# Mixture of experts on one core: the up product two experts behind the down product, with four buffers for the parts of z

## The chip, the cores and the metric

The kernel runs on 1 core of a Trainium2 chip. A core has TensorE for matrix products (PE in the profile, and PEld for its weight loads), VectorE (DVE), ScalarE (ACT), GpSimd (POOL) and SyncE (SP, which issues the DMAs). Each works through its own list of instructions in order and waits on semaphores that the others raise. The metric is the device time of one launch in microseconds (us), lower is better.

## The reference

The model makes tokens of 64 images, joins text tokens to them, applies one attention layer and then one mixture of experts. Only the last part is touched:

```python
def _L0_ffn_ref(x, w1, b1, w2, b2, down_w, down_b, up_w, gamma, beta):
    # x: (64, 273, 192); 8 experts, 192 -> 256 -> 192, the best 2 of 8 per token
    logits = _gelu(x @ w1 + b1) @ w2 + b2
    routing = jax.nn.softmax(logits, axis=-1)
    topv, topi = jax.lax.top_k(routing, TOP_K)
    sparse = jnp.sum(jax.nn.one_hot(topi, E, dtype=routing.dtype) * topv[..., None], axis=-2)
    sparse = sparse / (jnp.sum(sparse, axis=-1, keepdims=True) + EPS)
    z = _gelu(jnp.einsum('bsh,ehd->bsed', x, down_w) + down_b)
    expert_out = jnp.einsum('bsed,edh->bseh', z, up_w)
    moe_out = jnp.einsum('bseh,bse->bsh', expert_out, sparse)
    return _layer_norm(x + moe_out, gamma, beta)
h = h + _L0_ffn_ref(_layernorm(h, axis=-1), ...)
```

## The kernel before

Tokenizing and attention run first, in some 2620 us; `mix_experts` has the rest. It cuts the 17472 tokens into 39 tiles of 448 (4 blocks of 112 tokens) and computes all 8 experts for every tile. Products need more precision than one pass gives, so both factors are split into a high part (the upper bits) and a low part (the rest).

The work is a pipeline written out by hand. Each engine runs `step` once per tile; a step works on several tiles at once: `next` (load, statistics and `normalise` of the coming tile), `front` (transposes, routing network and gates), `experts` (the tile whose experts are computed) and `end` (the tile that is finished). Steps 0 to 3 and the last three are unrolled; the 17 pairs between are a hardware loop. Inside a step a Python loop over the iterations e = 0 to 7, one per expert, sets every engine's order:

- TensorE: `down(e)`, 10 matmuls into `m_hid`; in some iterations a piece of `front` (u = 0, 1, 2 transposes, 3 and 4 the routing network); then `up(e-1)`, 24 matmuls of the parts of z into `m_up_ps`. The up product of expert 7 falls into iteration 0 of the next step.
- ScalarE: `gelu(e)` makes `m_z` from `m_hid`, `high_z(e)` copies the high part to `m_zh`. Then pieces of `front`: copies of the transposes to `m_xT` in iterations 0 and 1, `high_x` in 2, the exponential of the gates in 5.
- VectorE: `split_z(e)` (`m_z_top`, the upper bits, line 40, then half of the low part `m_zl`, line 1524), then `sums(e-1)`, which adds the gated up product to `m_acc` (line 1552). Behind these come, by iteration: 0 `final_statistics` of the end tile (`m_fst`, `m_fmv`), 1 `split_x` (`m_x_top`, `m_x_st`), 2 `final_normalise` (`m_y`), 3 `statistics` of the next tile (`m_bst`, `m_mv`), 4 `normalise` (`m_x`, eight instructions), 5 to 7 the parts of the gates, with `m_shifted` (line 1480) the last of part 0 and `m_routing` (line 1485) in part 1.
- GpSimd: `low_z(e)`, the other half of `m_zl` (line 1241), and behind it: 1 `finish` part 0 (`m_frstd`), 2 `low_x` (`m_x_st`), 3 `deviation` (`m_rstd`, for `normalise`) and `finish` part 1 (`m_y` times gamma, line 1223), 4 `finish` part 2 (`m_y` plus `m_hb`, line 1228), 6 `residual` (`m_hb`, line 1209).

The semaphore waits around the change are these. `up` waits for all three parts of z and, per half of `m_up_ps`, for the sums of the expert before, as the two banks are not doubled. `m_zh` and `m_zl` have two buffers each, by the parity of e. `split_z(e)` waits for both halves of `gelu(e)`. The exponential on ScalarE waits for `m_shifted`, and `gelu(6)` stands behind it in ScalarE's order.

Of the kernel before, what the change touches and what calls it, by code (L numbers as in the profile page):

```python
# [5 lines left out]
ALU = mybir.AluOpType  # L6
# [948 lines left out]
def mix_experts(nc, ctx, sems, sb_const, mixed, w1, b1, w2, b2, down_w, down_b, up_w, gamma, beta, out):  # L955
# [12 lines left out]
    TP, T = 112, 4  # L968
# [17 lines left out]

    raw = sb("m_raw", [128, NE * 3 * DH])
    raw_w1 = sb("m_raw_w1", [128, 3, RH])
# [44 lines left out]
    z_top = [sb(f"m_z_top{a}", [128, M2, N]) for a in range(2)]  # L1033
    z_high = [sb(f"m_zh{a}", [128, M2, N], F32R) for a in range(2)]
    z_low = [sb(f"m_zl{a}", [128, M2, N], F32R) for a in range(2)]
    acc = [sb(f"m_acc{p}", [TP, T, E]) for p in range(2)]
    y = [sb(f"m_y{p}", [TP, T, E]) for p in range(2)]

# [72 lines left out]
    N_WEIGHTS = 7  # L1111
    RAW_PARTS = [4, 4, 2]

    raw_down = raw[:].rearrange("p (n j o) -> p n j o", n=NE, j=3)
    raw_up = raw[:, 0:NE * M2 * E].rearrange("p (n m o) -> p n m o", n=NE, m=M2)
    UP = NE + 1

    def weight_split(i):


        which = 0 if i == 0 else 1 if i < UP else 2
        if which == 2:
            raw_w = raw_up[:, i - UP]
            top = w_top[i % 2][:, 0:M2 * E].rearrange("p (a o) -> p a o", a=M2)
            return which, raw_w, top, [(up_high[:, i - UP], top)], [(up_low[:, i - UP], raw_w, top)]
        raw_w, stack = (raw_down[:, i - 1], down_st[:, i - 1]) if which else (raw_w1[:], w1_st[:])
# [13 lines left out]
    with nc.Block() as block:  # L1140

        @block.sync
        def _(sp):
# [20 lines left out]
            for j, pair in enumerate(PAIRS):  # L1164
                for o, i in thirds(pair):
                    dma(raw_down[o, :, j, :], down_w[:, i, :].rearrange("n p o -> p n o"), raw_in[1])
            load((1, 0, 1))
# [4 lines left out]
            def step(st):  # L1172
                if st.next is not None and not st.first:
                    n, k, p = st.next
                    wait(sp, xn_ready, T * (n - 1))
                    wait(sp, hb_ready, n - 1)
                    load(st.next)
                if st.end is not None:
                    n, k, p = st.end
                    sp.wait_ge(final, FINAL_OPS * (n + 1))  # L1180
                    rows = dst[bass.ds(n * N, N)].rearrange("(t p) e -> p t e", p=TP)
                    dma(rows, y[p][:], stored[p])

# [5 lines left out]
        def _(pool):  # L1189
# [22 lines left out]
            def finish(tile, part):  # L1212

                n, k, p = tile
                if part == 0:
                    pool.wait_ge(fstats, 2 * T * (n + 1))
                    settled(pool, sb_const)
                    nc.gpsimd.tensor_scalar(frstd[:, :, 0], fmv[:, :, 1], LN_EPS, None, ALU.add).then_inc(final, 1)
                    pool.wait_ge(final, FINAL_OPS * n + 1)
                    nc.gpsimd.tensor_tensor(frstd[:, :, 1], frstd[:, :, 0], minus_half[:], ALU.pow).then_inc(final, 1)  # L1220
                elif part == 1:
                    pool.wait_ge(final, FINAL_OPS * n + 3)
                    nc.gpsimd.tensor_tensor(y[p][:], y[p][:], gamma_bc[:].to_broadcast([TP, T, E]), ALU.mult
                                            ).then_inc(final, 1)
                else:
                    pool.wait_ge(final, FINAL_OPS * n + 4)
                    pool.wait_ge(hb_ready, n + 1)
                    nc.gpsimd.tensor_tensor(y[p][:], y[p][:], h_beta[p][:], ALU.add).then_inc(final, 1)

# [6 lines left out]
            def low_z(e, st):  # L1236

                n, k, p = st.experts
                pool.wait_ge(z_top_ready, NE * n + e + 1)
                wait(pool, up_ready, 2 * (NE * n + e - 1))  # L1240
                nc.gpsimd.tensor_tensor(z_low[e % 2][:, 1, :], z[e % 2][:, 1, :], z_top[e % 2][:, 1, :],  # L1241
                                        ALU.subtract).then_inc(z_low_rest, 1)

            def step(st):
                for e in range(NE):
                    if st.experts is not None:
                        low_z(e, st)
# [14 lines left out]
        def _(pe):  # L1262
# [47 lines left out]
            def up(e, tile):  # L1310
# [32 lines left out]
        def _(act):  # L1343
# [72 lines left out]
        def _(dve):  # L1416
# [99 lines left out]
            def split_z(e, st):  # L1516
# [39 lines left out]
            def step(st):  # L1556
# [95 lines left out]
```

## Time and profile before

| what | value |
|---|---|
| device time, median of 3 runs (lowest, highest) | 4330.97 us (4306.4, 4346.76) |
| the profiled execution: its time, its span | 4357.2 us, 4355.5 us |
| busy share of the span: PE, PEld, DVE, ACT, POOL | 86%, 75%, 67%, 49%, 45% |
| mean granted clock of TensorE, whole span | 0.887 of full speed |

Times in the rows are microseconds from the span's start, of this one profiled execution. The mixture of experts runs from 2620 us to the end; one pair of tiles takes about 87 us there. A row of the timeline merges neighbouring instructions of one kind ("x4"), and a bracket tells how long the engine sat idle before and what released it.

### The profile page before, as it was taken

How to read it: one execution, taken by the hardware profiler on the slowest of the kernel's cores; microseconds unless marked ns; L12 is line 12 of the kernel's file. 1: busy time of each engine (PE TensorE's matmuls, PEld its weight loads, DVE VectorE, ACT ScalarE, POOL GpSimd, SP SyncE). 2: the span in 40 equal slices, each digit the busy share in tenths (PEclk: the TensorE clock that was granted, in tenths of full speed). 3: DMA queues.
4: the chain of work that ended last, by engine and by line, in shares of the span. 5: the costliest groups of instructions: out<-in, count | busy, mean ns of one | idle time of the engine just before them, and what ended most of it. 6: DMA issues, size and time to landing. Idle time of an engine off the chain costs nothing. (4 is left out here: it accounts for less than half of the span.)

```text
span 4355.5 us, 93258 instructions
## 1 busy us (share of the span) xinstructions
PE 3766.8 (86%) x30047; PEld 3271.0 (75%) x30047; DVE 2909.4 (67%) x6422; ACT 2130.8 (49%) x3646; POOL 1956.7 (45%) x1929
## 2 busy tenths in 40 slices
PE   5995888888888888888888885999899999999998
PEld 5894676777667777777776754888888888888887
DVE  3554655555655566666555546888888888888886
ACT  4662444444444444544444444555455555555554
POOL 0002544444544455554444422555455545554555
PEclk9997877877988788888777776999999999999999
DMA  6542544444544445454444422000000000000000
GB/s 151 144 134 51 61 60 54 54 54 54 69 56 54 54 57 68 54 67 58 54 54 56 57 32 62 17 17 16 16 16 16 16 16 16 16 19 13 19 13 13
DMA packets 273205, 208.14 MB, mean 48 GB/s; under 512 B 25360, under 2 KB 269296, under 8 KB 269296
## 3 DMA queue, kind: packets, MB, share of 16 engines
q1 hardware_dynamic: 271872, 194.14, 29.8%
q10 hardware_dynamic: 1008, 9.63, 0.7%
q8 instruction: 208, 3.41, 0.4%
q14 instruction: 117, 0.96, 0.1%
HBM read 85.87 MB, written 36.47 MB: 28 GB/s over the span
## 5 line engine op out<-in xcount | busy, mean ns | idle before, releaser
L934 DVE TENSOR_REDUCE a_mx<-a_sm 96x3 f32<-96x819 f32 x768 | 770.9, 1004 | 796.9 <-PE a_sm L731 774.8
L795 ACT ACTIVATE a_p<-a_st 96x819 f32<-96x819 f32 x768 | 652.8, 850 | 862.6 <-PE a_st L728 858.6
L1241 POOL TENSOR_TENSOR m_zl<-m_z,m_z_top 128x448 fp32r<-128x448 f32 x312 | 465.2, 1491 | 733.3 <-DVE m_z_top L40 733.3
L1294 PE MATMUL m_hid<-m_x_st,m_down_st 128*128 128x448 f32 x3120 | 699.8, 370 | 0.0
L728 PE MATMUL a_st<-a_qst,a_kst 98*96 98x273 bf16 x2304 | 489.4, 330 | 225.8 <-DMA a_qst<-a_mlo 132.1
L728 PE MATMUL a_sm<-a_kst,a_qst 96*96 96x273 bf16 x2304 | 574.0, 329 | 52.1 <-DVE a_mx L934 27.8
L1294 PEld LDWEIGHTS m_hid<-m_x_st,m_down_st 128*128 128x128 f32 x3120 | 568.1, 190 | 40.9
L1374 ACT CAST m_zh<-m_z_top 128x896 fp32r<-128x896 f32 x312 | 294.4, 944 | 578.6 <-DVE m_z_top L40 578.6
L1136 PE MATMUL m_up_ps<-m_up_low,m_zh 128*112 128x192 f32 x2496 | 466.8, 269 | 73.9 <-POOL m_zl L1241 72.5
L728 PEld LDWEIGHTS a_st<-a_qst,a_kst 98*96 98x96 bf16 x2304 | 288.7, 146 | 289.4 <-issue 203.8
L728 PEld LDWEIGHTS a_sm<-a_kst,a_qst 96*96 96x96 bf16 x2304 | 328.3, 143 | 206.6 <-DVE a_mx L934 116.6
L731 PE MATMUL a_sm<-neg_diag,ident_bf 96*96 96x96 bf16 (+1 forms) x2304 | 467.6, 224 | 16.5 <-issue 16.5
L636 POOL TENSOR_SCALAR_AFFINE_SELECT a_p<-a_p 96x380 f32<-96x380 f32 (+2 forms) x576 | 286.0, 527 | 431.6 <-ACT a_p L795 431.6
L1367 ACT ACTIVATE m_z<-m_hid,m_downb 128x448 f32<-128x448 f32 x624 | 384.5, 636 | 190.3 <-PE m_hid L1294 186.4
L1136 PE MATMUL m_up_ps<-m_up_high,m_zl 128*112 128x192 f32 x2496 | 455.2, 264 | 0.0
L1136 PE MATMUL m_up_ps<-m_up_high,m_zh 128*112 128x192 f32 x2496 | 454.8, 264 | 0.0
L1136 PEld LDWEIGHTS m_up_ps<-m_up_low,m_zh 128*112 128x112 f32 x2496 | 359.6, 180 | 111.5 <-DVE m_acc L1552 92.8
L623 POOL TENSOR_SCALAR a_hn<-a_hf,a_mv,a_rstd 96x64 f32<-96x64 f32 (+1 forms) x384 | 424.0, 1119 | 18.4 <-POOL a_rstd L616 18.4
L1552 DVE SCALAR_TENSOR_TENSOR m_acc<-m_up_ps,m_gates,m_acc 112x192 f32<-112x192 f32 x1092 | 382.4, 409 | 30.3 <-PE m_up_ps L1136 30.1
L708 PE MATMUL a_work<-a_p,a_vst 96*32 96x273 f32 x4608 | 370.1, 462 | 1.4 <-POOL a_p L636 1.4
L1136 PEld LDWEIGHTS m_up_ps<-m_up_high,m_zh 128*112 128x112 f32 x2496 | 351.1, 181 | 0.0
L1136 PEld LDWEIGHTS m_up_ps<-m_up_high,m_zl 128*112 128x112 f32 x2496 | 351.1, 181 | 0.0
(147 smaller groups left out, 6518.7 us busy)
## 6 DMA issues: line engine op xcount, KB each, us to landing
a_qst<-a_parts SPq DMA_DIRECT2D x384, 102.4 KB, 4.5
a_kst<-a_parts SPq DMA_DIRECT2D x384, 102.4 KB, 5.3
t_pix<-x SPq DMA_DIRECT2D x24, 1568.0 KB
m_h<-mixed_scratch SPq DMA_DIRECT2D x39, 336.0 KB, 3.3
out<-m_y SPq DMA_DIRECT2D x39, 336.0 KB, 2.9
tokens_scratch<-t_tok ACTq DMA_DIRECT2D x8, 1176.0 KB
a_hf<-tokens_scratch SPq DMA_DIRECT2D x64, 144.0 KB
a_hr<-tokens_scratch SPq DMA_DIRECT2D x64, 144.0 KB
```

What stands on the lines that cost most here:

```text
L623: last = nc.gpsimd.tensor_scalar(hn[:, t, o:o + size], h_front[r][:, t, 0:size], mv[:, t, 0:1], rstd[:, t:t + 1], ALU.subtract, ALU.mult)
L708: last = pe.matmul(wb[i * STRIP:(i + 1) * STRIP, 0:NT], v_st[r][:, t, HG * j + i, :], prob[j][:, i, t, :], start=(t == 0), stop=(t == T - 1))
L728: last = pe.matmul(bank[0:96, t, 0:NT], left[0:rows, h, t * TP:(t + 1) * TP], right[0:rows, h, 0:NT], start=True, stop=not mask)
L731: last = pe.matmul(bank[0:96, t, t * TP:t * TP + width], ident_bf[0:96, 0:96], neg_diag[0:96, 0 if t == 0 else 1, 0:width], start=False, s ...
L795: nc.scalar.activation(prob[h // HG][:, h % HG], st[0:96, :, 0:NT], ACT.Exp).then_inc(exp_done, 1)
L934: nc.vector.tensor_reduce(mx[:, :, h], sm[0:96, :, 0:NT], AX.X, ALU.max).then_inc(max_done, 1)
L1136: last = pe.matmul(o, left[a](k), right[b](k), start=(i == 0), stop=(i == len(pairs) - 1))
L1241: nc.gpsimd.tensor_tensor(z_low[e % 2][:, 1, :], z[e % 2][:, 1, :], z_top[e % 2][:, 1, :], ALU.subtract).then_inc(z_low_rest, 1)
L1294: last = pe.matmul(o, left[:, i, :], right[:, j, :], start=(i == 0), stop=(i == NL - 1))
L1367: nc.scalar.activation(z[e % 2][:, m, :], hid[M2 * (e % 2) + m][:, 0:N], ACT.Gelu, bias=down_b_sb[:, e, m:m + 1]).then_inc(z_ready, 1)
L1374: nc.scalar.copy(z_high[e % 2][:], z_top[e % 2][:]).then_inc(z_high_ready, 1)
L1552: nc.vector.scalar_tensor_tensor(acc[p][:, t, :], upb[t // 2][0:TP, (t % 2) * E:(t % 2 + 1) * E], gates[p][:, t, e:e + 1], before[:, t, 0: ...
```

## The change

`up` and `sums` follow two experts behind `down` (LAG = 2) instead of one, so the up products of experts 6 and 7 fall into iterations 0 and 1 of the next step. The high and low parts of z get four buffers each (ZB = 4), and their writers wait for the up product of four experts back. The end of a tile moves with it: `final_statistics` from iteration 0 to 1, `final_normalise` from 2 to 3, the parts of `finish` from 1, 3, 4 to 2, 4, 5. To make room, the staging buffer of the weights is cut into two halves; the down weights come in eight transfers instead of four, and `acc` and `y` live in the second half, so that they are called `m_raw` in the changed kernel.

```diff
+    LAG = 2
+    ZB = 4
-    raw = sb("m_raw", [128, NE * 3 * DH])
+    raw = [sb(f"m_raw{a}", [128, NE // 2 * 3 * DH]) for a in range(2)]
-    z_high = [sb(f"m_zh{a}", [128, M2, N], F32R) for a in range(2)]
-    z_low = [sb(f"m_zl{a}", [128, M2, N], F32R) for a in range(2)]
-    acc = [sb(f"m_acc{p}", [TP, T, E]) for p in range(2)]
-    y = [sb(f"m_y{p}", [TP, T, E]) for p in range(2)]
+    z_high = [sb(f"m_zh{a}", [128, M2, N], F32R) for a in range(ZB)]
+    z_low = [sb(f"m_zl{a}", [128, M2, N], F32R) for a in range(ZB)]
+    held = [raw[1][0:TP, a * T * E:(a + 1) * T * E].rearrange("p (t e) -> p t e", t=T) for a in range(4)]
+    acc, y = held[0:2], held[2:4]
...
-                    dma(raw_down[o, :, j, :], down_w[:, i, :].rearrange("n p o -> p n o"), raw_in[1])
+                    for a in range(2):
+                        some = down_w[a * NE // 2:(a + 1) * NE // 2, i, :]
+                        dma(raw_down[a][o, :, j, :], some.rearrange("n p o -> p n o"), raw_in[1])
...
@@ GpSimd @@
-                wait(pool, up_ready, 2 * (NE * n + e - 1))
+                wait(pool, up_ready, 2 * (NE * n + e + 1 - ZB))
-                    if st.end is not None and e in (1, 3, 4):
-                        finish(st.end, (1, 3, 4).index(e))
+                    if st.end is not None and e in (2, 4, 5):
+                        finish(st.end, (2, 4, 5).index(e))
...
@@ TensorE @@
-                    if e == 0 and st.end is not None:
-                        up(NE - 1, st.end)
-                    if e > 0 and st.experts is not None:
-                        up(e - 1, st.experts)
+                    if e < LAG and st.end is not None:
+                        up(NE + e - LAG, st.end)
+                    if e >= LAG and st.experts is not None:
+                        up(e - LAG, st.experts)
...
@@ VectorE @@
                     if st.experts is not None:
                         split_z(e, st)
-                        if e > 0:
-                            sums(e - 1, st.experts)
-                    if st.end is not None and e == 0:
-                        sums(NE - 1, st.end)
-                        final_statistics(st.end)
+                        if e >= LAG:
+                            sums(e - LAG, st.experts)
+                    if st.end is not None and e < LAG:
+                        sums(NE + e - LAG, st.end)
+                        if e == LAG - 1:
+                            final_statistics(st.end)
                     if st.front is not None and e == 1:
                         split_x(st.front)
-                    if st.end is not None and e == 2:
+                    if st.end is not None and e == 3:
                         final_normalise(st.end)
```

VectorE, iterations 0 and 1 of a step (`m_fst` is the final statistics, `m_x_top` the start of `split_x`), before:

```order
L40 TENSOR_SCALAR m_z_top<-m_z 128x896
L1524 TENSOR_TENSOR m_zl<-m_z,m_z_top 128x448
L1552 SCALAR_TENSOR_TENSOR m_acc<-m_up_ps,m_gates,m_acc 112x192 x4
L1452 BN_STATS m_fst<-m_acc 112x6 x4
L1456 BN_AGGR m_fmv<-m_fst 112x2 x4
L40 TENSOR_SCALAR m_z_top<-m_z 128x896
L1524 TENSOR_TENSOR m_zl<-m_z,m_z_top 128x448
L1552 SCALAR_TENSOR_TENSOR m_acc<-m_up_ps,m_gates,m_x 112x192 x4
L40 TENSOR_SCALAR m_x_top<-m_xT 128x1344
```

and in the changed kernel, from the second of these sums on, up to iteration 2:

```order
L1458 BN_STATS m_fst<-m_raw 112x6 x4
L1462 BN_AGGR m_fmv<-m_fst 112x2 x4
L40 TENSOR_SCALAR m_x_top<-m_xT 128x1344
L1519 TENSOR_TENSOR m_x_st<-m_xT,m_x_top 64x448
L40 TENSOR_SCALAR m_z_top<-m_z 128x896
```

The final statistics have moved one iteration back and stand directly ahead of `split_x`.

VectorE, iterations 2 to 4 (`m_y` is the final normalisation, `m_bst` the statistics of the next tile), before:

```order
L40 TENSOR_SCALAR m_z_top<-m_z 128x896
L1524 TENSOR_TENSOR m_zl<-m_z,m_z_top 128x448
L1552 SCALAR_TENSOR_TENSOR m_acc<-m_up_ps,m_gates,m_acc 112x192 x4
L1443 TENSOR_SCALAR m_y<-m_acc,m_fmv,m_frstd 112x192 x4
L40 TENSOR_SCALAR m_z_top<-m_z 128x896
L1524 TENSOR_TENSOR m_zl<-m_z,m_z_top 128x448
L1552 SCALAR_TENSOR_TENSOR m_acc<-m_up_ps,m_gates,m_acc 112x192 x4
L1422 BN_STATS m_bst<-m_h 112x6 x4
L1426 BN_AGGR m_mv<-m_bst 112x2 x4
L40 TENSOR_SCALAR m_z_top<-m_z 128x896
```

and now, where `m_raw<-m_raw,m_fmv,m_frstd` is the final normalisation:

```order
L40 TENSOR_SCALAR m_z_top<-m_z 128x896
L1530 TENSOR_TENSOR m_zl<-m_z,m_z_top 128x448
L1558 SCALAR_TENSOR_TENSOR m_raw<-m_up_ps,m_gates,m_x 112x192 x4
L40 TENSOR_SCALAR m_z_top<-m_z 128x896
L1530 TENSOR_TENSOR m_zl<-m_z,m_z_top 128x448
L1558 SCALAR_TENSOR_TENSOR m_raw<-m_up_ps,m_gates,m_raw 112x192 x4
L1449 TENSOR_SCALAR m_raw<-m_raw,m_fmv,m_frstd 112x192 x4
L1428 BN_STATS m_bst<-m_h 112x6 x4
L1432 BN_AGGR m_mv<-m_bst 112x2 x4
L40 TENSOR_SCALAR m_z_top<-m_z 128x896
```

Iteration 2 has lost its extra work; iteration 3 has both the final normalisation and the next tile's statistics.

GpSimd, iterations 2 to 5 (`m_x_st` is `low_x`, `m_rstd` is `deviation`), before:

```order
L1241 TENSOR_TENSOR m_zl<-m_z,m_z_top 128x448
L1233 TENSOR_TENSOR m_x_st<-m_xT,m_x_top 128x448
L1241 TENSOR_TENSOR m_zl<-m_z,m_z_top 128x448
L1202 TENSOR_SCALAR m_rstd<-m_mv 112x4
L1204 TENSOR_TENSOR m_rstd<-m_rstd,m_mh 112x4
L1223 TENSOR_TENSOR m_y<-m_y,m_gamma 112x768
L1241 TENSOR_TENSOR m_zl<-m_z,m_z_top 128x448
L1228 TENSOR_TENSOR m_y<-m_y,m_hb 112x768
L1241 TENSOR_TENSOR m_zl<-m_z,m_z_top 128x448 x2
```

and now, from the end of iteration 2's part of z (the rows of `m_frstd` come behind it):

```order
L1222 TENSOR_SCALAR m_frstd<-m_fmv 112x4
L1224 TENSOR_TENSOR m_frstd<-m_frstd,m_mh 112x4
L1237 TENSOR_TENSOR m_x_st<-m_xT,m_x_top 128x448
L1246 TENSOR_TENSOR m_zl<-m_z,m_z_top 128x448
L1206 TENSOR_SCALAR m_rstd<-m_mv 112x4
L1208 TENSOR_TENSOR m_rstd<-m_rstd,m_mh 112x4
L1246 TENSOR_TENSOR m_zl<-m_z,m_z_top 128x448
L1227 TENSOR_TENSOR m_raw<-m_raw,m_gamma 112x768
L1246 TENSOR_TENSOR m_zl<-m_z,m_z_top 128x448
L1232 TENSOR_TENSOR m_raw<-m_raw,m_hb 112x768
L1246 TENSOR_TENSOR m_zl<-m_z,m_z_top 128x448
```

The product with gamma has moved behind the part of z of iteration 4, and the sum with `m_hb` behind that of iteration 5.

## Rows read from the trace of the kernel before

**Rows 1.** Busy us of each engine from 2720 to 4290 us, where tiles repeat.

```profile
2720.00:4290.00 1570.00, 1447.58 (x10849) 1349.15 (x10849) 1316.04 (x3428) 825.65 (x1208) 820.54 (x586) 0.99 0.06 16
```

**Rows 2.** Waits in that stretch: who waited for whom, us, times, longest.

```profile
PE m_up_ps L1136 <- POOL m_zl L1241: 70.3, 71, 1.4
```

**Rows 3.** Timeline of PE, the up product in iteration 7 of one tile.

```profile
3568.67 0.44 PE L1136 MATMUL m_up_ps<-m_up_low,m_zh 128*112 128x192 f32 x2 [1.38 <-POOL m_zl L1241]
```

**Rows 4.** Timeline of VectorE, iterations 0 to 6 of the same tile.

```profile
3535.02 0.63 DVE L40 TENSOR_SCALAR m_z_top<-m_z 128x896 uint32<-128x896 uint32 x1
...
3537.73 1.14 DVE L1452 BATCH_NORM_STATS2 m_fst<-m_acc 112x6 f32<-112x192 f32 x4
...
3539.32 0.62 DVE L40 TENSOR_SCALAR m_z_top<-m_z 128x896 uint32<-128x896 uint32 x1
...
3540.62 1.39 DVE L1552 SCALAR_TENSOR_TENSOR m_acc<-m_up_ps,m_gates,m_x 112x192 f32<-112x192 f32 x4
3541.92 0.85 DVE L40 TENSOR_SCALAR m_x_top<-m_xT 128x1344 uint32<-128x1344 uint32 x1
...
3543.46 0.63 DVE L40 TENSOR_SCALAR m_z_top<-m_z 128x896 uint32<-128x896 uint32 x1
...
3545.97 1.90 DVE L1443 TENSOR_SCALAR m_y<-m_acc,m_fmv,m_frstd 112x192 f32<-112x192 f32 x4
3547.80 0.61 DVE L40 TENSOR_SCALAR m_z_top<-m_z 128x896 uint32<-128x896 uint32 x1
...
3550.29 1.13 DVE L1422 BATCH_NORM_STATS2 m_bst<-m_h 112x6 f32<-112x192 f32 x4
...
3551.94 0.63 DVE L40 TENSOR_SCALAR m_z_top<-m_z 128x896 uint32<-128x896 uint32 x1
...
3555.38 4.85 DVE L1434 TENSOR_SCALAR m_x<-m_h,m_mv,m_rstd 112x64 f32<-112x64 f32 x8
3560.15 0.61 DVE L40 TENSOR_SCALAR m_z_top<-m_z 128x896 uint32<-128x896 uint32 x1
...
3563.19 0.19 DVE L1480 TENSOR_TENSOR m_shifted<-m_logits,m_lmax 112x32 f32<-112x32 f32 x1
3566.15 0.63 DVE L40 TENSOR_SCALAR m_z_top<-m_z 128x896 uint32<-128x896 uint32 x1 [2.77 <-ACT m_z L1367]
...
3567.35 1.39 DVE L1552 SCALAR_TENSOR_TENSOR m_acc<-m_up_ps,m_gates,m_acc 112x192 f32<-112x192 f32 x4
```

**Rows 5.** Timeline of ScalarE, iterations 1 to 3 of the same tile.

```profile
3537.45 1.18 ACT L1367 ACTIVATE m_z<-m_hid,m_downb 128x448 f32<-128x448 f32 x2
...
3545.90 0.63 ACT L1367 ACTIVATE m_z<-m_hid,m_downb 128x448 f32<-128x448 f32 x1
```

**Rows 6.** Timeline of GpSimd, iterations 3 to 6 of the same tile.

```profile
3554.10 1.85 POOL L1223 TENSOR_TENSOR m_y<-m_y,m_gamma 112x768 f32<-112x768 f32 x1
3555.92 1.13 POOL L1241 TENSOR_TENSOR m_zl<-m_z,m_z_top 128x448 fp32r<-128x448 f32 x1
3557.02 1.85 POOL L1228 TENSOR_TENSOR m_y<-m_y,m_hb 112x768 f32<-112x768 f32 x1
...
3566.94 1.49 POOL L1241 TENSOR_TENSOR m_zl<-m_z,m_z_top 128x448 fp32r<-128x448 f32 x1 [4.52 <-DVE m_z_top L40]
3568.39 1.84 POOL L1209 TENSOR_TENSOR m_hb<-m_h,m_beta 112x768 f32<-112x768 f32 x1
```

**Rows 7.** VectorE's routing product, all of 2720 to 4290 us; then the one at 3569.08.

```profile
L1485 DVE TENSOR_TENSOR m_routing<-m_ex,m_rtotal x36: 1181/1190/1209, 2753.9 to 4261.7; 112x32 f32<-112x32 f32 x36
...
3569.08 1.20 DVE L1485 TENSOR_TENSOR m_routing<-m_ex,m_rtotal 112x32 f32<-112x32 f32 x1
```

**Rows 8.** VectorE, normalisations: first tiles, the pair's other tile, last tiles.

```profile
2701.18 2.13 DVE L1434 TENSOR_SCALAR m_x<-m_h,m_mv,m_rstd 112x64 f32<-112x64 f32 x8
...
3514.33 4.47 DVE L1434 TENSOR_SCALAR m_x<-m_h,m_mv,m_rstd 112x64 f32<-112x64 f32 x8
...
4318.33 1.24 DVE L1443 TENSOR_SCALAR m_y<-m_acc,m_fmv,m_frstd 112x192 f32<-112x192 f32 x4
```

More of the change, by code:

```diff
@@ L1111, in mix_experts @@
     N_WEIGHTS = 7
-    RAW_PARTS = [4, 4, 2]
-    raw_down = raw[:].rearrange("p (n j o) -> p n j o", n=NE, j=3)
-    raw_up = raw[:, 0:NE * M2 * E].rearrange("p (n m o) -> p n m o", n=NE, m=M2)
+    RAW_PARTS = [4, 8, 2]
+    raw_down = [w[:].rearrange("p (n j o) -> p n j o", n=NE // 2, j=3) for w in raw]
+    raw_up = raw[0][:].rearrange("p (n m o) -> p n m o", n=NE, m=M2)
     UP = NE + 1
@@ L1125, in weight_split @@
             return which, raw_w, top, [(up_high[:, i - UP], top)], [(up_low[:, i - UP], raw_w, top)]
-        raw_w, stack = (raw_down[:, i - 1], down_st[:, i - 1]) if which else (raw_w1[:], w1_st[:])
+        raw_w, stack = (raw_down[(i - 1) // 4][:, (i - 1) % 4], down_st[:, i - 1]) if which else (raw_w1[:], w1_st[:])
         size = stack.shape[2]
@@ L1181, in step @@
                     rows = dst[bass.ds(n * N, N)].rearrange("(t p) e -> p t e", p=TP)
-                    dma(rows, y[p][:], stored[p])
+                    dma(rows, y[p], stored[p])
             steps(sp, step)
@@ L1222, in finish @@
                     pool.wait_ge(final, FINAL_OPS * n + 3)
-                    nc.gpsimd.tensor_tensor(y[p][:], y[p][:], gamma_bc[:].to_broadcast([TP, T, E]), ALU.mult
+                    nc.gpsimd.tensor_tensor(y[p], y[p], gamma_bc[:].to_broadcast([TP, T, E]), ALU.mult
                                             ).then_inc(final, 1)
@@ L1227, in finish @@
                     pool.wait_ge(hb_ready, n + 1)
-                    nc.gpsimd.tensor_tensor(y[p][:], y[p][:], h_beta[p][:], ALU.add).then_inc(final, 1)
+                    nc.gpsimd.tensor_tensor(y[p], y[p], h_beta[p][:], ALU.add).then_inc(final, 1)
             def low_x(tile):
@@ L1239, in low_z @@
                 pool.wait_ge(z_top_ready, NE * n + e + 1)
-                wait(pool, up_ready, 2 * (NE * n + e - 1))
-                nc.gpsimd.tensor_tensor(z_low[e % 2][:, 1, :], z[e % 2][:, 1, :], z_top[e % 2][:, 1, :],
+                wait(pool, up_ready, 2 * (NE * n + e + 1 - ZB))
+                nc.gpsimd.tensor_tensor(z_low[e % ZB][:, 1, :], z[e % 2][:, 1, :], z_top[e % 2][:, 1, :],
                                         ALU.subtract).then_inc(z_low_rest, 1)
@@ L1322, in up @@
                         last = three_passes(pe, upb[j][0:TP, i * E:(i + 1) * E],
-                                            (lambda m: z_high[e % 2][:, m, rows], lambda m: z_low[e % 2][:, m, rows]),
+                                            (lambda m: z_high[e % ZB][:, m, rows], lambda m: z_low[e % ZB][:, m, rows]),
                                             (lambda m: up_high[:, e, m, :], lambda m: up_low[:, e, m, :]), M2)
@@ L1372, in high_z @@
                 act.wait_ge(z_top_ready, NE * n + e + 1)
-                wait(act, up_ready, 2 * (NE * n + e - 1))
-                nc.scalar.copy(z_high[e % 2][:], z_top[e % 2][:]).then_inc(z_high_ready, 1)
+                wait(act, up_ready, 2 * (NE * n + e + 1 - ZB))
+                nc.scalar.copy(z_high[e % ZB][:], z_top[e % 2][:]).then_inc(z_high_ready, 1)
             def high_x(tile):
@@ L1522, in split_z @@
                 dve.wait_ge(z_top_ready, NE * n + e + 1)
-                wait(dve, up_ready, 2 * (NE * n + e - 1))
-                nc.vector.tensor_tensor(z_low[e % 2][:, 0, :], z[e % 2][:, 0, :], z_top[e % 2][:, 0, :],
+                wait(dve, up_ready, 2 * (NE * n + e + 1 - ZB))
+                nc.vector.tensor_tensor(z_low[e % ZB][:, 0, :], z[e % 2][:, 0, :], z_top[e % 2][:, 0, :],
                                         ALU.subtract).then_inc(z_low_ready, 1)
```

## The prediction, made before the changed kernel ran

> **What bounds the kernel now.** Read the busy shares of the stretch in which tiles repeat first [rows 1]: of 1570 us TensorE is busy 1448 (92%), VectorE 1316 (84%). Both are high, so the next view is who waits for whom [rows 2]. TensorE waits 70.3 us there in 71 waits, two per tile (36 tiles lie in the stretch, as the routing product, one per tile, comes 36 times [rows 7]), for GpSimd's half of the low part of z. That is the wait which a lag of two experts takes away.
>
> A wait names only what ended last, so ask what is next. In iteration 7 the up product starts at 3568.67 [rows 3], 0.24 us behind GpSimd's part of z (3566.94 + 1.49 = 3568.43 [rows 6]). The same matmuls also wait for the first half of the sums on VectorE: they start at 3567.35 and the four take 1.39 [rows 4], so the half is done at 3568.05, and with the same 0.24 they would have freed TensorE at 3568.29. Only 0.38 of the 1.38 us belongs to GpSimd alone. The sums stay where they were, behind `split_z` of the same iteration, whatever the lag: with the new order the up product of iteration 7 waits for sums that VectorE makes in iteration 6, as before. So the rest of the wait is VectorE's.
>
> VectorE in turn hardly idles. From 3535.02 to 3563.38 [rows 4] its instructions follow one another, except for short waits on TensorE in iteration 4. Then it waits 2.77 us for `gelu(6)`, which stands behind the exponential, which waits for `m_shifted`. That is a ring: `normalise`, `split_z(5)`, sums, `m_shifted`, exponential, `gelu(6)`, `split_z(6)`, the gates, `split_z(0)`, whose high part precedes the copies that TensorE's transposes need, and so to the next `normalise`. It sets the period, and TensorE's waits are what it leaves over. I cost the change on this ring: how much later does each `split_z` start?
>
> **The moved end of a tile.** I replay the tile of [rows 4] with its first `split_z` fixed at 3535.02.
> - Iterations 0 and 1. Before, the final statistics (3537.73 to 3539.32, 1.59 us) filled the time until `gelu(1)` was done (3537.45 + 1.18 = 3538.63 [rows 5]). Without them `split_z(1)` starts at 3538.66, gaining 0.66. Sums follow 1.30 later (3539.32 to 3540.62) and take 1.39: 3541.35. Now the final statistics, 1.59, and `split_x`, 1.54 (3541.92 to 3543.46), put `split_z(2)` at 3544.51 instead of 3543.46.
> - Iteration 2. Nothing follows the sums now. From `split_z` to the end of the sums is 2.51 (3543.46 to 3545.97), so VectorE is free at 3547.02. But `gelu(3)` comes behind `high_z(2)` and `high_x` on ScalarE: it starts 2.44 behind `split_z(2)` (3543.46 to 3545.90 [rows 4, 5]) and takes 1.18 for both halves: 3544.51 + 2.44 + 1.18 = 3548.13. So 1.1 us of VectorE are lost and `split_z(3)` starts at 3548.16 instead of 3547.80.
> - Iteration 3. 2.49 for `split_z` and sums (3547.80 to 3550.29), 1.83 for the final normalisation (3545.97 to 3547.80), 1.65 for the statistics (3550.29 to 3551.94): `split_z(4)` at 3554.13 instead of 3551.94, 2.19 late.
> - Iteration 4. `normalise` comes 2.51 later, at 3556.64 instead of 3555.38. Before, 0.93 of the 3.44 there were waits for the up product, which is now long done; so 1.26 late.
>
> The pair's other tile, replayed in the same way from its own timeline, is 1.08 late; I take the mean, +1.17 us.
>
> Two of these prices depend on GpSimd. The final normalisation takes 1.24 at the end of the kernel, with GpSimd idle [rows 8], and here 1.83. In iteration 3 it meets at most the next part of z: between +0 and -0.59, and I take -0.3, since GpSimd's `low_x` and that part end anywhere between 3550.6 and 3552.1 while it starts at 3550.65. `normalise` takes 2.13 in the first tiles, with GpSimd idle [rows 8], here 4.77 (3555.38 to 3560.15), with 3.55 us of GpSimd's work inside (0.57, 1.13 and 1.85 [rows 6]): 0.74 us lost per us of overlap. Now the sum with `m_hb` (1.85) is gone from it, and what remains is about 0.8 of the part of z and 1.85 of the product with gamma: 2.13 + 0.74 x 2.65 = 4.09, which saves 0.68 here and 0.30 in the other tile, whose `normalise` took 4.47 [rows 8] (4.39 to the next start). Mean -0.5.
>
> **The moved `finish`.** The sum with `m_hb` now stands right behind GpSimd's part of z in iteration 5, as `residual` already does in iteration 6. There [rows 6, 7] GpSimd starts the `m_hb` addition at 3568.39 and ends at 3570.23; VectorE's routing product, a small one with both inputs in SBUF, ends at 3570.28, just behind it, and takes 1.19 us in all 36 tiles, while `m_shifted`, of the same size and kind, takes 0.19 in iteration 5 with GpSimd free [rows 4]. Carried to iteration 5: GpSimd's work would end 4.08 behind `split_z(5)` (3566.15 to 3570.23) and `m_shifted` 0.05 later, at +4.13; before it ended at 3563.38, +3.23. So +0.90 us, with 0 and 1.0 (1.19 less 0.19) as the ends. I take 0.90, since the two places are built alike. And here VectorE's small instruction releases the exponential, so its whole delay goes into the ring.
>
> By the Trainium skill (SBUF — State Buffer, Who interferes with whom) a VectorE instruction with two SBUF inputs and a GpSimd one that reads SBUF exclude each other, and the one that starts first blocks the other for its whole length. By that rule the full delay falls due, and 0 is no end.
>
> **What is removed, and the rest.** TensorE gains 0.38 on each of its two waits per tile, 0.76 x 36 = 27 us; it spends them waiting for the copies that follow `split_z(0)`, so I count nothing; they count in full if VectorE is not the bound. Four buffers for z free writers that no row shows waiting for a buffer: nothing. At the very end one more up product stands behind the last down product: 0 to 4.3 us (no more than an iteration, 3543.46 to 3547.80), taken as 3. The eight transfers carry the same bytes; nothing, at most a few us, once.
>
> **The sum.** Per tile 1.17 - 0.3 - 0.5 + 0.90 = 1.27 us; times 36 is 46, with the end 49 us. From the profiled 4357.2 that gives 4406; the median of the runs before is 26 us lower, so 4331 + 49 = 4380, 1.1% slower. Its own bounds: per tile 1.17 - 0.59 - 0.68 + 0.90 = 0.8 to 1.17 - 0.30 + 1.0 = 1.87, so 29 to 67 and 0 to 4 for the end: 4360 to 4402.
>
> **The rivals.**
> - TensorE is the bound after all and its waits just go: 70 us less, 3 for the end, 4331 - 67 = 4264, faster. For it speaks that TensorE is busiest [rows 1] and that GpSimd is named as the releaser [rows 2]. It decides if the sums of iteration 6 are done before TensorE needs them; against it stands that they would have freed it only 0.38 earlier. The Trainium skill (Perfetto Trace Analysis, Identifying Performance Opportunities) says to find the gaps on the busiest engine and make what they wait for end sooner; that rule would bring this out, and the 0.38 of [rows 3] speak against it.
> - A wash: `m_shifted` isn't held up, for example because GpSimd's sum starts later, and both normalisations are cheap. Per tile 1.17 - 0.59 - 0.5 = 0.1, less up to half of TensorE's 0.76, or plus up to 0.5 if the normalisations gain little: -0.3 to 0.6, so -11 to 22, 4320 to 4353, about 4337.
> - Worse: in iteration 3 GpSimd's `low_x` (the size of a part of z, so the 1.13 of [rows 6] or about 1.1) starts ahead of `split_z(3)` and holds it as the routing product is held. In my replay it could start between 3548.2 and 3549.4, `split_z(3)` at 3548.16. 1.27 + 1.1 = 2.4 per tile, 86 + 3: 4420. The skill's rule above, that who starts first blocks the other, is what this would rest on.
>
> **How the numbers follow.** The forecast gets 0.54, the wash 0.20, TensorE as the bound 0.13, worse 0.13. A difference under 1% (43 us) can hardly be told from no change here: the three runs before lie 40 us apart. The range leaves out TensorE as the bound and a little of worse: from 4318 to 4425. The forecast reaches from 4360 to 4402, of which the part below 4374 is within 1%, some 0.15 of its 0.54. So: faster by over 1% 0.13, within 1% 0.20 + 0.15 = 0.35, slower by over 1% 0.39 + 0.13 = 0.52.
>
> **What would show it.** In the changed kernel's profile: no waits of TensorE's up product for GpSimd's part of z, but waits of a like number for `acc` (there `m_raw`) on VectorE; about 1.1 us of idle on VectorE ahead of `split_z(3)`; `split_z(4)` 19.1 us behind `split_z(0)` instead of 16.9; `m_shifted` at 1.0 to 1.2 us instead of 0.19; `normalise` at 4.1 to 4.4; a pair of tiles at 89 to 90 us instead of 87. A period under 86 us, with VectorE waiting often for TensorE, would make the prediction wrong, as would `m_shifted` at 0.19.

## The result and the profile after

The changed kernel takes 4419.56 us (median of 4 runs, 4409.72 to 4451.3), the kernel before in the same comparison 4338.86 (4306.4 to 4381.11). The ratio is 1.0195, 95% interval 1.0118 to 1.0272: slower by 2%. The forecast was 1.1% slower. The first stages, which no edit here touches, take some tens of us more or less from run to run (the first routing product comes between 2621 and 2711 us in the profiles of this document), and comparisons leave out runs more than 1.5% above the fastest of their kernel, so ratios and medians of all runs can differ. The sharper number is the mean pair of tiles in the loop, from the 5th routing product to the 37th, over 16; it is read from one profiled execution of each kernel. It went from 86.50 to 91.36 us, +4.86. From the first routing product to the last that makes 1634.8 and 1718.4, +83.6 us.

Start where [rows 1 and 2] started. Busy us by engine in the stretch of repeating tiles after the change (the stretch, then PE, PEld, DVE, ACT, POOL with their instructions, the granted clock, the DMA share, GB/s):

```profile
2730.00:4350.00 1620.00, 1456.83 (x10609) 1352.71 (x10608) 1314.33 (x3354) 788.12 (x1178) 766.02 (x571) 0.96 0.06 15
```

TensorE is at 90% of the stretch instead of 92%. The waits of the same stretch (who waits for whom, us, times, longest):

```profile
DVE m_z_top L40 <- ACT m_z L1372: 169.2, 107, 2.8
PEld m_up_ps L1138 <- DVE m_raw L1558: 137.7, 79, 2.6
...
PE m_up_ps L1138 <- DVE m_raw L1558: 110.3, 70, 2.3
```

The waits for GpSimd's part of z are gone, as the change wants. In their place stand 70 waits for VectorE's sums, 1.58 us each, where there were 71 of 0.99 [rows 2]. The engine that is waited for is VectorE, so follow its timeline through the tile that matches [rows 4] (start, length, what released it in brackets):

```profile
3556.59 0.63 DVE L40 TENSOR_SCALAR m_z_top<-m_z 128x896 uint32<-128x896 uint32 x1
...
3560.23 0.63 DVE L40 TENSOR_SCALAR m_z_top<-m_z 128x896 uint32<-128x896 uint32 x1 [0.95 <-ACT m_z L1372]
...
3566.16 0.63 DVE L40 TENSOR_SCALAR m_z_top<-m_z 128x896 uint32<-128x896 uint32 x1
...
3569.86 1.62 DVE L40 TENSOR_SCALAR m_z_top<-m_z 128x896 uint32<-128x896 uint32 x1 [1.01 <-ACT m_z L1372]
...
3573.36 1.24 DVE L1449 TENSOR_SCALAR m_raw<-m_raw,m_fmv,m_frstd 112x192 f32<-112x192 f32 x4
3574.51 1.13 DVE L1428 BATCH_NORM_STATS2 m_bst<-m_h 112x6 f32<-112x192 f32 x4
...
3576.10 0.63 DVE L40 TENSOR_SCALAR m_z_top<-m_z 128x896 uint32<-128x896 uint32 x1
...
3578.61 4.24 DVE L1440 TENSOR_SCALAR m_x<-m_h,m_mv,m_rstd 112x64 f32<-112x64 f32 x8
3582.76 0.61 DVE L40 TENSOR_SCALAR m_z_top<-m_z 128x896 uint32<-128x896 uint32 x1
...
3585.81 1.07 DVE L1486 TENSOR_TENSOR m_shifted<-m_logits,m_lmax 112x32 f32<-112x32 f32 x1
3589.65 0.63 DVE L40 TENSOR_SCALAR m_z_top<-m_z 128x896 uint32<-128x896 uint32 x1 [2.77 <-ACT m_z L1372]
```

Two instructions have grown: `m_z_top` of iteration 3, 1.62 us instead of 0.61, and `m_shifted`, 1.07 instead of 0.19. GpSimd shows what stands beside them:

```profile
3569.85 1.14 POOL L1237 TENSOR_TENSOR m_x_st<-m_xT,m_x_top 128x448 fp32r<-128x448 f32 x1
...
3584.99 1.83 POOL L1232 TENSOR_TENSOR m_raw<-m_raw,m_hb 112x768 f32<-112x768 f32 x1
```

`low_x` starts 0.01 us ahead of `m_z_top` and ends at 3570.99; `m_z_top` ends at 3571.48. The addition of `m_hb` ends at 3586.82, `m_shifted` at 3586.88. I call such an instruction held: by the profile it has started, but it ends late, behind GpSimd's. It is so in every tile: in all 36 of the stretch `low_x` starts 0.00 to 0.02 us ahead of this `m_z_top`, which takes 1.60 to 1.64 us. VectorE's groups of the repeating stretch, after (count, busy us, mean ns, idle before):

```profile
L40 DVE TENSOR_SCALAR m_z_top<-m_z 128x896 uint32<-128x896 uint32 x286 | 214.7, 751 | 228.8 <-ACT m_z L1372 169.2 <-issue 48.9 <-DVE m_above L1492 7.8
...
L1486 DVE TENSOR_TENSOR m_shifted<-m_logits,m_lmax 112x32 f32<-112x32 f32 x35 | 37.5, 1071 | 1.2
```

and of the kernel before:

```profile
L40 DVE TENSOR_SCALAR m_z_top<-m_z 128x896 uint32<-128x896 uint32 x293 | 182.9, 624 | 172.5 <-ACT m_z L1367 112.4 <-issue 49.5 <-DVE m_above L1486 7.8
...
L1480 DVE TENSOR_TENSOR m_shifted<-m_logits,m_lmax 112x32 f32<-112x32 f32 x36 | 6.9, 191 | 1.3
```

The mean `m_z_top` grew by 127 ns; one in eight held for 1.0 us makes just that. `m_shifted`, with 1.05 to 1.09 us in all its 35 rows, is held 0.88 us on average.

Last, two tiles after the change, from routing product to routing product, without and with the jump of the hardware loop (columns as above):

```profile
3549.11:3592.57 43.46, 39.47 (x299) 36.21 (x299) 36.77 (x94) 21.94 (x33) 21.48 (x17) 1.00 0.06 16
3592.57:3640.98 48.41, 42.09 (x300) 39.30 (x299) 36.95 (x94) 22.17 (x33) 21.47 (x17) 0.93 0.05 15
```

and three of before, the first without a jump, the others with one:

```profile
3527.66:3569.08 41.42, 39.29 (x300) 36.48 (x299) 36.15 (x94) 22.57 (x33) 22.74 (x17) 1.00 0.06 17
3569.08:3613.37 44.29, 39.25 (x300) 36.48 (x299) 36.13 (x94) 22.55 (x33) 22.69 (x17) 1.00 0.06 16
3654.74:3700.37 45.63, 40.68 (x300) 37.99 (x299) 35.99 (x95) 22.66 (x33) 21.30 (x17) 0.96 0.06 16
```

At full granted clock this tile without a jump went from 41.42 to 43.46, +2.04. Over the 16 pairs the tiles without a jump went from a mean of 41.36 to 43.62 us (+2.3) and those with one from 45.13 to 47.74 (+2.6). The granted clock is lower in many of them: before, all tiles without a jump ran at 1.00, and of those with one 5 at 1.00 and 11 at 0.96; after, 9 without a jump ran at 1.00 and 7 at 0.96 or 0.97, and all 16 with one at 0.93 to 0.95.

### The profile page after: what moved, and what is told of

It is laid out like the page before. It is cut to its first block and busy times, and to the rows that moved or that the text cites. A ratio compares the mean times of both kernels' runs of the same rounds, so it can differ in the third digit from the quotient of the medians.

```text
span 4418.2 us, 93256 instructions
## 1 busy us (share of the span) xinstructions
PE 3787.0 (86%) x30047; PEld 3289.0 (74%) x30047; DVE 2938.3 (67%) x6422; ACT 2110.6 (48%) x3646; POOL 1922.0 (44%) x1929
## 5 line engine op out<-in xcount | busy, mean ns | idle before, releaser
L1299 PE MATMUL m_hid<-m_x_st,m_down_st 128*128 128x448 f32 x3120 | 709.1, 374 | 0.0
L1138 PE MATMUL m_up_ps<-m_up_low,m_zh 128*112 128x192 f32 x2496 | 480.1, 275 | 115.6 <-DVE m_raw L1558 114.8
L1138 PEld LDWEIGHTS m_up_ps<-m_up_low,m_zh 128*112 128x112 f32 x2496 | 370.4, 186 | 155.3 <-DVE m_raw L1558 137.7
L1138 PE MATMUL m_up_ps<-m_up_high,m_zh 128*112 128x192 f32 x2496 | 468.4, 271 | 0.0
L1138 PE MATMUL m_up_ps<-m_up_high,m_zl 128*112 128x192 f32 x2496 | 468.1, 270 | 0.0
L1372 ACT ACTIVATE m_z<-m_hid,m_downb 128x448 f32<-128x448 f32 x624 | 373.2, 630 | 110.0 <-PE m_hid L1299 108.3
L40 DVE TENSOR_SCALAR m_z_top<-m_z 128x896 uint32<-128x896 uint32 x312 | 231.9, 743 | 256.4 <-ACT m_z L1372 196.6
L1558 DVE SCALAR_TENSOR_TENSOR m_raw<-m_up_ps,m_gates,m_raw 112x192 f32<-112x192 f32 x1092 | 381.4, 409 | 25.5 <-PE m_up_ps L1138 24.4
L1138 PEld LDWEIGHTS m_up_ps<-m_up_high,m_zh 128*112 128x112 f32 x2496 | 364.7, 187 | 0.0
```

The costliest lines, as they stand in the source:

```text
L40: return engine.tensor_scalar(o.bitcast(mybir.dt.uint32), i.bitcast(mybir.dt.uint32), 0xFFFFF000, None, ALU.bitwise_and)
L1138: last = pe.matmul(o, left[a](k), right[b](k), start=(i == 0), stop=(i == len(pairs) - 1))
L1299: last = pe.matmul(o, left[:, i, :], right[:, j, :], start=(i == 0), stop=(i == NL - 1))
L1372: nc.scalar.activation(z[e % 2][:, m, :], hid[M2 * (e % 2) + m][:, 0:N], ACT.Gelu, bias=down_b_sb[:, e, m:m + 1]).then_inc(z_ready, 1)
L1558: nc.vector.scalar_tensor_tensor(acc[p][:, t, :], upb[t // 2][0:TP, (t % 2) * E:(t % 2 + 1) * E], gates[p][:, t, e:e + 1], before[:, t, 0: ...
```

## The experiments

Theory: VectorE's ring sets the period. What costs is where the ends of a tile stand, and which of VectorE's instructions meet GpSimd's; the lag itself is free. The rivals: the lag, the four buffers or the layout cost something, or the growth of `m_z_top` and `m_shifted` is a symptom that would be paid elsewhere if it went.

| kernel | median us (runs) | ratio to before (95%) | mean pair | mean tile without, with jump |
|---|---|---|---|---|
| before | 4338.86 (4) | | 86.50 | 41.4, 45.1 |
| the change | 4419.56 (4) | 1.0195 (1.0118 to 1.0272) | 91.36 | 43.6, 47.7 |
| ends only | 4430.47 (4) | 1.0224 (1.0129 to 1.0318) | 91.71 | 43.9, 47.8 |
| lag only | 4430.53 (4) | 1.0257 (1.0141 to 1.0373) | 89.65 | 42.7, 47.0 |
| change, addition held | 4397.90 (4) | 1.0210 (1.0122 to 1.0298) | 89.41 | 42.6, 46.8 |
| change, `low_x` first | 4378.53 (4) | 1.0161 (1.0075 to 1.0247) | 89.32 | 42.6, 46.7 |
| change, both | 4368.43 (4) | none | 87.41 | 41.6, 45.8 |
| before, addition late | 4327.35 (10) | 0.9929 (0.9835 to 1.0024) | 84.46 | 39.9, 44.6 |
| before, GpSimd out of the way | 4277.20 (10) | 0.9903 (0.9842 to 0.9964) | 81.67 | 38.9, 42.7 |
| the same with the lag | 4263.43 (4) | 0.9894 (0.9777 to 1.0011) | 81.90 | 39.0, 42.9 |

The kernel before had a median of 4330.91 beside the ends, the lag, the held addition and `low_x` first, and of 4353.7 beside the last four. One run of lag only took 8865.67 us, for a reason that the record does not show, and stands in its median; the other three took 4385.29 to 4453.82. The times alone do not separate the held addition or `low_x` first from the change, as their intervals overlap; what these two runs show is read from the pairs and the rows.

**The ends alone.** The kernel before, one expert of lag, two buffers, its layout; only the ends of a tile stand where the change puts them.

```diff
-                    if st.end is not None and e in (1, 3, 4):
-                        finish(st.end, (1, 3, 4).index(e))
+                    if st.end is not None and e in (2, 4, 5):
+                        finish(st.end, (2, 4, 5).index(e))
...
+                    if st.end is not None and e == 1:
                         final_statistics(st.end)
...
-                    if st.end is not None and e == 2:
+                    if st.end is not None and e == 3:
                         final_normalise(st.end)
```

> The kernel before (up one expert behind, two buffers), with the end of a tile moved as in the change: final statistics in iteration 1, final normalisation in 3, the parts of finish in 2, 4, 5. Theory of the ring (the order on VectorE and GpSimd sets the period, the lag is without effect): almost all of the loss, a pair of tiles near 91 us instead of 86.6, m_shifted near 1.07 us, split_z(3) near 1.6 us, time about 4415. Rival (the lag, the four buffers or the new place of acc and y cost the time): as the kernel before, about 4340, a pair near 87.

The pair came out at 91.71, with `m_z_top` at a mean of 747 ns and `m_shifted` at 1062. So the whole loss is there with a lag of one, and lag, buffers and layout are not needed for it. TensorE's waits, in this kernel again put down to GpSimd, are 113.8 us in 75 waits: the name in the wait changes with the lag, the length does not.

**The lag alone.** The changed kernel with `final_normalise` and `finish` in their old iterations.

```diff
-                    if st.end is not None and e in (2, 4, 5):
-                        finish(st.end, (2, 4, 5).index(e))
+                    if st.end is not None and e in (1, 3, 4):
+                        finish(st.end, (1, 3, 4).index(e))
...
-                    if st.end is not None and e == 3:
+                    if st.end is not None and e == 2:
                         final_normalise(st.end)
```

> The changed kernel (up two behind, four buffers), with the end of a tile where it was as far as the sums allow: final statistics in iteration 1 (they can't come earlier), final normalisation in 2, finish in 1, 3, 4. Ring: split_z(2) about 1.05 us late, which the wait for the up product in iteration 4 (0.93) swallows, so about 0.1 us per tile and the tail: 4340 to 4350, a pair near 87, m_shifted 0.19, split_z(3) 0.61. Rival 1 (the lag itself costs): about 4420. Rival 2 (the lag helps TensorE as soon as VectorE isn't burdened): 27 to 70 us less than before, 4270 to 4312.

A miss: 89.65, not near 87. `final_statistics` must still follow the last sums, now in iteration 1, so `split_z(4)` comes 1.15 late; I thought that the 0.93 us of waits for TensorE, gone ahead of `normalise`, would pay for it. VectorE there:

```profile
3554.15 0.63 DVE L40 TENSOR_SCALAR m_z_top<-m_z 128x896 uint32<-128x896 uint32 x1
...
3556.65 5.77 DVE L1440 TENSOR_SCALAR m_x<-m_h,m_mv,m_rstd 112x64 f32<-112x64 f32 x8
3562.35 0.61 DVE L40 TENSOR_SCALAR m_z_top<-m_z 128x896 uint32<-128x896 uint32 x1
```

and GpSimd:

```profile
3556.31 1.84 POOL L1227 TENSOR_TENSOR m_raw<-m_raw,m_gamma 112x768 f32<-112x768 f32 x1
3558.12 1.13 POOL L1246 TENSOR_TENSOR m_zl<-m_z,m_z_top 128x448 fp32r<-128x448 f32 x1
3559.21 1.84 POOL L1232 TENSOR_TENSOR m_raw<-m_raw,m_hb 112x768 f32<-112x768 f32 x1
```

`normalise` does start almost on time, but takes 5.77 us, since GpSimd's run of three now lies almost wholly beside it: 4.40 us from 3556.65 to 3561.05, where it was 3.49 before. It is followed by `split_z(5)` 1.30 us after that run ends; before it was 1.28 (3558.87 and 3560.15 [rows 4, 6]). The run stands behind `deviation`, which waits for the statistics on VectorE, which are 1.15 late. So in these two kernels `normalise` ends with GpSimd's run, and a wait that goes ahead of `normalise` gives hardly anything.

**The held addition.** The changed kernel; GpSimd's addition of `m_hb` waits until `m_shifted` is done.

```diff
                     if st.end is not None and e in (2, 4, 5):
+                        if e == 5 and st.front is not None:
+                            pool.wait_ge(gate_step, GATE_OPS * st.front[0] + 3)
                         finish(st.end, (2, 4, 5).index(e))
```

> The changed kernel, where GpSimd's addition of m_hb (finish part 2, iteration 5) also waits until m_shifted is done. Ring: m_shifted back at 0.19, the addition falls into VectorE's wait of 2.77 us for gelu(6); 0.9 us less per tile, 32 in all: about 4388, a pair near 89.5. Rival (the hold is off the path, something else is late next): 4420, a pair near 91.3.

**`low_x` first.** The changed kernel; in iteration 2 GpSimd does `low_x` ahead of `finish` part 0, so that it is done before `split_z(3)`.

```diff
-                    if st.end is not None and e in (2, 4, 5):
-                        finish(st.end, (2, 4, 5).index(e))
                     if st.front is not None and e == 2:
                         low_x(st.front)
+                    if st.end is not None and e in (2, 4, 5):
+                        finish(st.end, (2, 4, 5).index(e))
```

> The changed kernel, where GpSimd makes low_x ahead of finish part 0 in iteration 2, so that it ends about 0.2 us before split_z(3) starts. Ring: split_z(3)'s first instruction 0.6 us instead of 1.6, 1.0 us less per tile, 36 in all: about 4384, a pair near 89.3. Rival (the 1.0 us is taken from a wait further on, or the two small instructions of finish part 0 hold split_z(3) in its place): 4410 to 4420.

Each took only its own hold away and gave about a microsecond per tile back, 1.95 and 2.04 us per pair. With the addition held:

```profile
L40 DVE TENSOR_SCALAR m_z_top<-m_z 128x896 uint32<-128x896 uint32 x282 | 211.0, 748 | 227.8 <-ACT m_z L1374 167.7 <-issue 49.6 <-DVE m_above L1494 7.8
L1488 DVE TENSOR_TENSOR m_shifted<-m_logits,m_lmax 112x32 f32<-112x32 f32 x36 | 6.9, 192 | 1.2
```

and with `low_x` first:

```profile
L40 DVE TENSOR_SCALAR m_z_top<-m_z 128x896 uint32<-128x896 uint32 x283 | 176.9, 625 | 230.2 <-ACT m_z L1372 169.8 <-issue 49.7 <-DVE m_above L1492 7.8
...
L1486 DVE TENSOR_TENSOR m_shifted<-m_logits,m_lmax 112x32 f32<-112x32 f32 x35 | 38.0, 1085 | 1.2
```

**Both at once.** The two edits above together.

> The changed kernel with both edits that took a hold away one by one: low_x ahead of finish part 0, and the addition of m_hb behind m_shifted. Ring: the two add up, 91.4 - 1.95 - 2.04 = 87.4 us per pair, some 70 us less than the changed kernel, about 4350. Rival (one takes its time from the other): 89 us per pair, about 4385.

The pair is 87.41, so the two add up: 3.95 of the 4.86 us are these two holds, and the rival that they are a symptom falls. A tile without a jump takes 41.6, next to 41.4 before. The 0.91 us per pair that stay lie near what the prediction's other terms make, 1.17 - 0.3 - 0.5 = 0.37 per tile or 0.74 per pair; most of them (0.68) fall to the tiles with a jump.

**The addition late, in the kernel before.** If the place of GpSimd's work is what costs, then the kernel before can gain by it. Part 2 of `finish` goes to iteration 5, behind `m_shifted`, and so out of `normalise`.

```diff
-                    if st.end is not None and e in (1, 3, 4):
-                        finish(st.end, (1, 3, 4).index(e))
+                    if st.end is not None and e in (1, 3, 5):
+                        if e == 5 and st.front is not None:
+                            pool.wait_ge(gate_step, GATE_OPS * st.front[0] + 3)
+                        finish(st.end, (1, 3, 5).index(e))
```

> The kernel before with one edit: finish part 2 (the addition of m_hb) goes from iteration 4 to 5 and waits until m_shifted is done. Theory of the ring and the hold: normalise ends about 1.3 to 1.6 us behind GpSimd's last operation in it, now the part of z of iteration 4, and not the addition; split_z(5) 1.5 us earlier, a pair of tiles at 83.5 us instead of 86.5, 50 to 55 us less: about 4280. Rival (normalise is slow by itself, or TensorE is the bound): as before, 4335.

The row of `normalise`, in a tile like that of 4.47 [rows 8]:

```profile
3540.30 2.91 DVE L1436 TENSOR_SCALAR m_x<-m_h,m_mv,m_rstd 112x64 f32<-112x64 f32 x8
```

and of the addition, which now waits for `m_shifted`:

```profile
3546.61 1.84 POOL L1228 TENSOR_TENSOR m_y<-m_y,m_hb 112x768 f32<-112x768 f32 x1 [1.18 <-DVE m_shifted L1482]
```

`split_z(5)` follows it at 3543.14, 1.8 us behind GpSimd's last operation in it (3541.33), where I expected 1.3 to 1.6. The pair is 84.46, 1 us short of what I expected; a tile without a jump gained 1.5 us, those with one (43.8 to 45.4) half a microsecond. The clock is part of this: in this profile the tiles without a jump ran at 1.00, those with one at 0.92 to 0.96. The timed interval reaches 1, so the time alone settles nothing.

**GpSimd out of the way.** The same, and two more: part 1 of `finish` ahead of `deviation`, so beside sums and statistics instead of `normalise`; and `residual` from iteration 6 to iteration 0 of the next step, away from the routing product.

```diff
+                    if st.experts is not None and e == 0:
+                        residual(st.experts)
...
-                    if st.next is not None and e == 3:
-                        deviation(st.next)
...
                         finish(st.end, (1, 3, 5).index(e))
+                    if st.next is not None and e == 3:
+                        deviation(st.next)
...
-                    if st.front is not None and e == 6:
-                        residual(st.front)
```

> The kernel before, with the edit of the run above and two more: the product with gamma ahead of deviation in iteration 3 (beside the statistics), and residual in iteration 0 of the next step (beside the final statistics) instead of behind the part of z of iteration 6. Ring: normalise at 2.1 to 2.5 us, the routing product at 0.2, 3.6 us less per tile on VectorE; then TensorE's own work, 39 to 39.5 us per tile without its waits, is the bound: a pair at 79 to 80 us, about 120 less: 4215. Rival (another wait of the ring comes in at once): a pair near 83, 4275.

Now the routing product and `normalise` are both as short as where GpSimd is idle, in VectorE's timeline:

```profile
3622.72 0.19 DVE L1487 TENSOR_TENSOR m_routing<-m_ex,m_rtotal 112x32 f32<-112x32 f32 x1
...
3650.03 2.13 DVE L1436 TENSOR_SCALAR m_x<-m_h,m_mv,m_rstd 112x64 f32<-112x64 f32 x8
```

The busy times of 2800 to 4200 us here:

```profile
2800.00:4200.00 1400.00, 1356.03 (x10218) 1279.20 (x10217) 1123.55 (x3220) 787.77 (x1134) 760.38 (x547) 0.98 0.06 17
```

TensorE is busy 97% of it, in the kernel before 1285.92 us (92%):

```profile
2800.00:4200.00 1400.00, 1285.92 (x9630) 1198.18 (x9629) 1169.41 (x3050) 731.32 (x1072) 722.66 (x519) 0.99 0.06 16
```

Not one matmul was changed; VectorE's shorter ring lets TensorE run. The pair is 81.67 where I expected 79 to 80: a tile with the jump is still 3.8 us longer than one without, which I had not counted. It is faster than both kernels: than the kernel before by 1.0%, with an interval that excludes 1.

**And the lag on top.** The lag-only kernel with the same moves of GpSimd's work. If TensorE had become the bound, the lag could now pay.

> The lag of two and four buffers, with the end of a tile in iterations 1 and 2 as in the run e2_lag_only, and the three moves of the run above on GpSimd. If TensorE is the bound once GpSimd is out of the way, the wait that the lag takes away is worth something at last: 0.4 to 0.8 us per tile below the run above, a pair 1 us shorter. If VectorE still sets the period: the same within 0.5 us per pair, or 1 us longer, since split_z(2) comes 1 us later.

81.90 against 81.67, the same. TensorE's waits for GpSimd's part of z were only 11.9 us in 35 waits from 2800 to 4200 us in the kernel without the lag, so there was little left to win. The comparison is not quite clean: with the lag `normalise` takes 2.68 us instead of 2.13, as GpSimd's part of z lies beside 0.8 us of it.

## Why the prediction missed its middle

The direction, the ring as the bound and most steps held. The time, 4419.56, is above the forecast's own bounds (4360 to 4402) and lies in the range only because that took in a part of "worse". It is this case, given 0.13, that came out, by its own mechanism. That its 4420 is so near is in part luck: it put 89 us on 4331, and 80.7 were measured on 4338.86. The step that failed is the replay of iteration 3, which takes `split_z(3)` as not held: 0 taken, 1.01 us measured. Behind `split_z(0)` of the tile, in us:

| step | before | predicted | measured |
|---|---|---|---|
| `split_z(1)` | 4.30 | -0.66 | -0.66 |
| `split_z(2)` | 8.44 | +1.05 | +1.13 |
| `split_z(3)`, start | 12.78 | +0.36 | +0.49 |
| `split_z(3)` held by `low_x` | | 0 | +1.01 |
| final normalisation, to the next start | 1.83 | -0.3 | -0.68 |
| `split_z(4)` | 16.92 | +1.89 (2.19 less 0.3) | +2.59 |
| `normalise`, to the next start | 4.77 | -0.68 | -0.62 |
| `m_shifted`, its length | 0.19 | +0.90 | +0.88 |
| `split_z(6)` | 31.13 | +1.18 | +1.93 |

- The moved end was priced well: 1.13 and 0.49 for 1.05 and 0.36, the idle ahead of `split_z(3)` 1.01 for 1.1, and the 0.93 of waits ahead of `normalise` went.
- `split_z(3)`: the replay had `low_x` start between 3548.2 and 3549.4 and `split_z(3)` at 3548.16. That is a margin of 0.04 us, and the replay's own errors were larger (0.13 for this start). It was no ground for giving the hold 0.13. In the trace `low_x` is ahead by 0.01. The rule that the prediction cites is about two SBUF inputs, and `m_z_top` reads one. By the Trainium skill (SBUF — State Buffer, Who interferes with whom) a VectorE instruction in a 2-port mode, one that takes both of VectorE's ports to SBUF, also excludes GpSimd, and the one that issues first has the shared pair for its whole instruction. The row fits, with 1.01 us lost of the 1.14 of `low_x`; no run here shows which mode `m_z_top` runs in.
- The final normalisation met nothing and took 1.24, the lower bound: -0.68. That is beyond the bound of -0.59 only because this took an instruction's length (1.24) from a distance between starts (1.83); distance from distance, it is 1.83 to 1.15. It paid back 0.38 of the hold. Together with 0.13 on the start these make 0.76, the 0.75 by which `split_z(6)` is later than forecast.
- `normalise` (4.24) and `m_shifted` (1.07) came out inside what was given, and taking the latter's hold away gave 1.95 per pair, 0.98 per tile for the 0.90 counted.
- TensorE: waits for GpSimd's part of z vanished and waits for the sums came in like number. Taking one releaser away from the busiest engine gave nothing. The Trainium skill (Perfetto Trace Analysis, Identifying Performance Opportunities) has the engine of highest occupancy optimized first, with TensorE judged by MFU (its share of peak arithmetic) or the busy share of its weight loads. By [rows 1] these loads are busy 86% of the stretch and VectorE 84%, too close to choose by; the gain came from shortening VectorE's ring, 4.83 us per pair and TensorE from 92 to 97%.
- The pair: 89 to 90 was forecast, 91.36 measured. Twice the 2.04 of a tile at full clock is 4.08 of the 4.86. The other 0.78 lies in tiles with the jump and in tiles whose granted clock is lower than before. How much the clock costs by itself was not tried.

## What to carry to other kernels

A wait names what ended last; before removing it, look for what would have ended next, and follow the in-order engine that hardly idles around its ring. Where GpSimd and VectorE both work from SBUF, price a moved instruction by what it now stands beside: put GpSimd's long ones beside VectorE's waits, statistics or sums from PSUM (here the statistics took 1.13 us with GpSimd idle and beside its product with gamma alike, and the sums 1.39 whether a part of z lay beside all of them or 1.1 us), and give an instruction that is next in a ring a wait on GpSimd's side rather than a race. When a replay leaves two starts closer than its own error, count the collision at even odds and let the forecast show it.

## What was not expected of the hardware

GpSimd's start, ahead by 0.02 us or less, went with 1.0 us lost per tile, and it fell the same way in every tile of the loop. Eight small VectorE instructions, 2.13 us alone, stretched to 5.77 beside 4.40 us of GpSimd's work and to 4.24 beside 2.57 in the changed kernel: 0.8 us lost per us. The next `split_z` came 1.3 and 1.6 us behind the end of that work.

After the change every tile with the loop's jump also has a lower clock; before, 11 of 16 had. VectorE idles about 3 us at each jump in both kernels (49.5 us in 17 jumps before, 48.9 after, put down to "issue"; 2.99 ahead of 3602.85 here). TensorE here waits 3.49 us for the copies of the transposes:

```profile
3605.01 1.01 PE L1279 MATMUL m_front<-ident,m_x 112*128 112x112 f32 x4 [3.49 <-ACT m_xT L1360]
```

and its granted clock around this wait goes as follows (columns as above, the clock third from the end):

```profile
3600.00:3603.00 3.00, 1.52 (x8) 1.04 (x6) 0.15 (x1) 0.00 (x0) 0.00 (x0) 1.00 0.01 3
3603.00:3606.00 3.00, 0.99 (x6) 0.99 (x6) 2.40 (x6) 2.41 (x5) 1.58 (x1) 0.76 0.01 3
3606.00:3609.00 3.00, 3.00 (x19) 3.00 (x18) 1.89 (x4) 1.82 (x3) 1.60 (x1) 0.50 0.00 0
3609.00:3612.00 3.00, 3.00 (x14) 2.86 (x14) 1.48 (x6) 0.00 (x0) 0.00 (x0) 0.61 0.00 0
3612.00:3615.00 3.00, 3.00 (x27) 2.90 (x27) 2.79 (x9) 1.27 (x2) 0.00 (x0) 1.00 0.00 0
```

The clock falls to the lower of its two levels (0.50, 1.2 GHz) toward the end of the wait, stays there though TensorE is then busy without a gap, and is back at 1.00 some 7 us later. In the kernel before, one tile with the jump took 44.29 us at a mean of 1.00 and another 45.63 at 0.96: by this difference such a fall is worth about 1.3 us there.
